# Issuing most DMAs of a three-stage transformer layer from three engines in turn

## The chip, the cores and the metric

The kernel runs on the 8 cores of one Trainium2 chip. Each core computes one of the 8 sequences of the batch, with all weights, and nothing is exchanged between cores. The metric is the device time of the slowest core, in microseconds (us). Times of the profile are those of core 3, the slowest of the profiled execution.

## The reference

One layer on x of shape (8, 4096, 2048): a layer norm, then the sum of x, a linear ("lightning") attention with decay, and a quantized FFN.

```python
xn  = layernorm(x)
# attention: 16 heads of 128, blocks of 256 rows, state kv carried over blocks
qkv = silu(xn @ w_qkv.T);  gate = sigmoid(xn @ w_gate.T)
o_inter = (q * q_decay) @ kv
o_intra = ((q @ k.T) * diag_decay) @ v
kv      = block_decay * kv + (k * k_decay).T @ v
attn    = (gate * rmsnorm(o_inter + o_intra)) @ w_out.T
# FFN: 2048 -> 2 x 5632 -> 2048, inputs rounded to 8-bit levels
x1, x3  = split(quant(xn) @ w13.T)
inner   = rmsnorm(relu(x1)**2 * x3)
ffn     = quant(inner) @ w2.T
out     = x + attn + ffn
```

## The kernel before

The kernel is written as a list of operations (class `Prog`). `Prog.op` adds one operation to an engine with the buffers that it reads and writes; from these the dependencies are worked out, and `Prog.emit` writes each engine's operations in the order of the list, with a wait ahead of each on whatever it depends on. An engine executes its own list in order, so a wait in front of one operation also holds all behind it. A DMA is an operation of the engine that issues it (SP is called `sync`, ScalarE `scalar`, GpSimd `gpsimd`). `dma` (L205) adds one, with the name of a semaphore family; a family belongs to one engine, and `RING` gives the number of semaphores that it uses in turn.

The work of a core runs in these stages:

- Tables of decays (first 150 us).
- Weights: `stage3` and `stage2` (L395 and L417) turn float32 weights into bf16 in DRAM, a chunk of 128 rows at a time: load into one of two buffers `wf32`, cast on GpSimd into one of two buffers `wbufS`, store. The 80 chunks of the attention weights are written first, loaded from SP and stored from GpSimd. The 132 chunks of the FFN weights (`ffn_steps`) are loaded, cast and stored by GpSimd alone; 18 or 19 are written behind each of the first seven attention tiles.
- Layer norm, four groups of 8 chunks of 128 rows: `p2_stats` (L470) loads x from ScalarE and collects sums and extremes; `p2_xform` (L535) loads x again, normalizes on ScalarE, and `p2_tr` (L451) transposes on TensorE, casts on VectorE into one of two buffers `tstg` and stores to `xns` and `xqs` from SP. Stores of the same 512 columns are written as writes of one buffer, so each waits for the one before it.
- Attention, eight tiles of 512 rows (`p3_tile`, L557): 16 loads of `xnT`, half from ScalarE and half from SP; 48 columns of q, k and gate with a 512 KB weight tile each (L573, four buffers `wbuf`, 16 matmuls, one eviction on ScalarE); v in four groups (L590); 32 head blocks (their `ddb` loads are L619); the output projection in four column chunks (L745), evicted by ScalarE through two buffers `aostg` and stored to `aos` from ScalarE. The order of the list is tile 0, its FFN weight chunks, layer-norm group 1, statistics of group 2, tile 1, and so on.
- FFN, eight tiles of 512 rows: `p4_txq` loads `xqT` as `xnT` was; `p4_w13` (L827) runs 44 iterations of two weight tiles from SP (L842) with 16 matmuls each (L846), then on ScalarE Relu, Square (L855) and, after VectorE's product `gat` (L858), Abs into `tmpb` (L870), and on GpSimd the square `sq2` (L861). `p4_quant2_iq` and `p4_iq` quantize (GpSimd L943 and L937, ScalarE L946), `p4_w2` (L956) runs four column chunks of 11 weight tiles from SP (L966, three buffers `wbuf2`). Each chunk ends with four output tiles: loads of `xres` and `aores` from ScalarE, an addition on VectorE (L993), one on GpSimd (L998) and a store from GpSimd (L1001), with two buffers for each.

SP computes nothing. In the list of one iteration of `p4_w13` the two weight loads are written ahead of the operations on the result, and behind all operations of the iteration before; the wait of a load is for the buffer that was used four tiles earlier.

## Time and profile before

| | |
|---|---|
| median of 2 runs | 9989.77 us (9680.84 and 10298.7) |
| the profiled execution | 9684.84 us, its span on core 3 is 9683.3 us |
| TensorE matmul | 6993.5 us, 72% of the span |
| VectorE, ScalarE, GpSimd | 15%, 20% and 19% |
| DMA | 1500.94 MB, mean 155 GB/s |
| DMA queues q1, q0 and q10 | 1057.41, 285.28 and 152.08 MB |
| mean granted TensorE clock, cores | 0.896 to 0.899 |

In the profile PE is TensorE's matmul, PEld its weight load, DVE is VectorE, ACT is ScalarE, POOL is GpSimd and SP is SyncE. A q behind an engine's name (SPq, ACTq) is its sequencer, which issues DMAs. Times of rows count from the start of the span. The layer norm and attention stages end at about 4915 us, the FFN takes the rest.

### The profile page before, as it was taken

Reading aid. Unit: us, or ns where it says so; the run is one execution under the profiler, and the core shown is the slowest. Engines: PE = TensorE matmul, PEld = TensorE weight load, DVE = VectorE, ACT = ScalarE, POOL = GpSimd, SP = SyncE. Lnnn points to the kernel's source line nnn. Section 1 sums busy time; section 2 is a strip of 40 time slices with the busy share of each in tenths; the row PEclk is TensorE's granted clock in tenths of the full one; section 3 lists DMA queues with packets and bytes.
Section 4 is the critical chain, followed back from the end, with each engine's and each line's share of the span. In section 5 each row is a group of like instructions: output and inputs, shape, how many; then the busy total and the mean of one; then the engine's idle time right before and its main releaser. Section 6 shows DMA issues by size and latency. Waiting matters only on the chain.

```text
span 9683.3 us, 96426 instructions; the slowest of 8 cores (9614.5 to 9683.3 us)
## 1 busy us (share of the span) xinstructions
PE 6993.5 (72%) x31350; PEld 3060.8 (32%) x31350; DVE 1500.5 (15%) x2769; ACT 1984.0 (20%) x3232; POOL 1822.7 (19%) x1890
## 2 busy tenths in 40 slices
PE   4001941852948788797888797988969789797897
PEld 3000420321413343343333342333424234242332
DVE  2002122033120220202211010110101101010110
ACT  1002211122221221212212021130212212122121
POOL 1432222220000000000003214131141411414113
PEclk9999965975969899898999998998989899898998
DMA  3877767764434344343343543535435354443534
GB/s 124 284 247 226 263 215 211 261 220 139 136 104 144 118 124 141 115 139 123 120 134 112 163 144 113 163 103 170 146 115 158 109 166 138 128 153 109 165 127 131
DMA packets 829571, 1500.94 MB, mean 155 GB/s; under 512 B 192375, under 2 KB 602266, under 8 KB 793754
## 3 DMA queue, kind: packets, MB, share of 16 engines
q1 hardware_dynamic: 680412, 1057.41, 35.6%
q0 software_dynamic: 60608, 285.28, 8.4%
q10 hardware_dynamic: 88064, 152.08, 5.1%
q8 instruction: 266, 4.36, 0.2%
q14 instruction: 221, 1.81, 0.1%
HBM read 1296.33 MB, written 197.17 MB: 154 GB/s over the span
## 4 chain that ended last, share of the span: by engine, by line
PE 61%; DMA 19%; POOL 8%; DVE 5%; issue 4%; ACT 3%; ACTq 0%; DVEq 0%; SPq 0%; POOLq 0%
PE ps L846 25%; PE ps L577 14%; PE ps L975 10%; PE ps L597 5%; POOL iqs L943 4%; DMA xns<-tstg 4%; PE ps L752 4%; DMA xqs<-tstg 3%; DMA aos<-aostg 2%; POOL iqT L937 2%; DMA xb<-x 2%; DMA out<-ostg 1%; PE ps L833 1%; DMA wgs<-wbufS 1%; DVE qkd L652 1%
## 5 line engine op out<-in xcount | busy, mean ns | idle before, releaser
L846 PE MATMUL ps<-xqT,wbuf 128*128 128x512 bf16 x11264 | 2507.7, 381 | 99.6 <-DMA xqT<-xqs 73.5
L975 PE MATMUL ps<-wbuf,iqT 128*128 128x512 bf16 x5632 | 1414.7, 405 | 518.8 <-DVE ostg L993 238.3
L577 PE MATMUL ps<-xnT,wbuf 128*128 128x512 bf16 x6144 | 1352.2, 384 | 309.0 <-DMA xnT<-xns 293.6
L846 PEld LDWEIGHTS ps<-xqT,wbuf 128*128 128x128 bf16 x11264 | 1079.0, 98 | 1442.0 <-issue 203.1
L861 POOL TENSOR_TENSOR sq<-gat 128x512 bf16<-128x512 bf16 x352 | 365.7, 1039 | 4937.7 <-PE ps L846 4812.6
L975 PEld LDWEIGHTS ps<-wbuf,iqT 128*128 128x128 bf16 x5632 | 546.0, 101 | 1396.1 <-issue 875.0
L577 PEld LDWEIGHTS ps<-xnT,wbuf 128*128 128x128 bf16 x6144 | 606.0, 99 | 1054.3 <-issue 345.0
L752 PE MATMUL ps<-wbuf,aT 128*128 128x512 bf16 x2048 | 542.7, 421 | 200.2 <-ACT aostg L761 167.8
L852 ACT ACTIVATE ascr<-ps 128x512 f32<-128x512 f32 x352 | 210.5, 598 | 2035.0 <-PE ps L846 2035.0
L456 PE MATMUL psBt<-eye,xqb 128*128 128x128 bf16 x512 | 69.8, 304 | 740.8 <-DVE xqb L552 529.0
L858 DVE TENSOR_TENSOR gat<-ascr,ps 128x512 bf16<-128x512 f32 x352 | 242.2, 688 | 1851.9 <-PE ps L846 1829.8
L597 PE MATMUL ps<-wbuf,xnT 128*128 128x512 bf16 x2048 | 468.2, 384 | 28.3 <-ACT v_tok L604 15.1
L870 ACT ACTIVATE tmpb<-gat,nwf_s 128x512 bf16<-128x512 bf16 x352 | 254.8, 724 | 1030.8 <-DVE gat L858 1030.8
L652 DVE TENSOR_TENSOR qkd<-ps,ddb 128x512 bf16<-128x512 f32 x256 | 175.2, 687 | 1778.4 <-PE ps L647 1753.2
L943 POOL TENSOR_TENSOR iqs<-gat,Ub 128x512 f32<-128x512 bf16 x352 | 407.5, 1159 | 167.5 <-DVE Ub L932 140.4
L405 POOL CAST wbufS<-wf 128x2048 bf16<-128x2048 f32 x136 | 257.8, 1895 | 907.3 <-DMA wf<-w 730.2
L993 DVE SCALAR_TENSOR_TENSOR ostg<-ps,qstats,xres 128x512 f32<-128x512 f32 x128 | 93.9, 749 | 1916.0 <-PE ps L975 1026.9
L752 PEld LDWEIGHTS ps<-wbuf,aT 128*128 128x128 bf16 x2048 | 209.3, 106 | 542.1 <-issue 373.4
L946 ACT ACTIVATE u16b<-iqs,cbr,nwf_s 128x512 f16<-128x512 f32 x352 | 287.6, 817 | 445.4 <-POOL iqs L943 445.4
L456 PE MATMUL psBt<-eye,xnb 128*128 128x128 bf16 x512 | 74.3, 301 | 419.7 <-DVE tstg L461 241.1
L461 DVE CAST tstg<-psBt 128x512 bf16<-128x512 f32 x256 | 174.0, 690 | 1239.0 <-DMA xns<-tstg 667.6
L998 POOL TENSOR_TENSOR ostg<-ostg,aores 128x512 f32<-128x512 f32 x128 | 147.9, 1155 | 1055.3 <-DVE ostg L993 1054.5
(154 smaller groups left out, 4288.7 us busy)
## 6 DMA issues: line engine op xcount, KB each, us to landing
wbuf<-w13s SPq DMA_DIRECT2D x704, 512.0 KB, 3.3
wbuf<-w2s SPq DMA_DIRECT2D x352, 512.0 KB, 4.3
wf<-w POOLq DMA_DIRECT2D x88, 1024.0 KB, 8.5
xb<-x ACTq DMA_DIRECT2D x64, 1024.0 KB, 7.3
wbuf<-wqs SPq DMA_DIRECT2D x128, 512.0 KB, 3.4
wbuf<-wks SPq DMA_DIRECT2D x128, 512.0 KB, 3.4
wbuf<-wgs SPq DMA_DIRECT2D x128, 512.0 KB, 3.5
wbuf<-wvs SPq DMA_DIRECT2D x128, 512.0 KB, 3.7
```

Source lines behind the costliest of these rows:

```text
L405: P.op("gpsimd", (lambda c_: lambda e: e.tensor_copy(wbufS[c_ % 2][:, :], wf32[c_ % 2][:, :]))(c), reads=[f32b], writes=[bfb], tag=f"C{key ...
L577: P.op("tensor", (lambda s_, b_, k_, x_: lambda e: e.matmul(ps[b_][:, :], wbuf[s_][:, 128 * k_:128 * (k_ + 1)], x_[:, T * k_:T * (k_ + 1)] ...
L597: P.op("tensor", (lambda k_, s_, ki_, tc_, x_: lambda e: e.matmul(ps[tc_][:, :], x_[:, T * k_ + 128 * tc_:T * k_ + 128 * (tc_ + 1)], wbuf[ ...
L652: P.op("vector", (lambda u_, p_: lambda e: e.tensor_mul(qkd[u_ % 2][:, :], ps[p_][:, 0:2 * BLK], ddb[u_ % 4][:, :]))(u, pqk), reads=[f"ps{ ...
L752: P.op("tensor", (lambda k_, s_, ki_, tc_: lambda e: e.matmul(ps[2 + tc_][:, :], aT[:, T * k_ + 128 * tc_:T * k_ + 128 * (tc_ + 1)], wbuf[ ...
L846: P.op("tensor", (lambda s_, b_, k_: lambda e: e.matmul(ps[b_][:, :], wbuf[s_][:, 128 * k_:128 * (k_ + 1)], xqT[:, T * k_:T * (k_ + 1)], s ...
L858: P.op("vector", (lambda j_, b_, s_: lambda e: e.tensor_mul(gat[:, T * j_:T * (j_ + 1)], a_scr[s_][:, :], ps[b_][:, :]))(jj, b3, asl), rea ...
L861: P.op("gpsimd", (lambda j_, s_: lambda e: e.tensor_mul(sq2[s_][:, :], gat[:, T * j_:T * (j_ + 1)], gat[:, T * j_:T * (j_ + 1)]))(jj, jj % 4),
L870: P.op("scalar", (lambda j_, s_: lambda e: e.activation(tmpb[s_][:, :], gat[:, T * j_:T * (j_ + 1)], AF.Abs, scale=nwf[:, j_:j_ + 1]))(jj, ...
L943: P.op("gpsimd", (lambda j_, sl_: lambda e: e.tensor_mul(iqs[sl_][:, :], gat[:, T * j_:T * (j_ + 1)], Ub[:, :]))(jj, s_), reads=[f"gat:{jj ...
L946: P.op("scalar", (lambda j_, sl_: lambda e: e.activation(u16b[sl_][:, :], iqs[sl_][:, :], AF.Identity, bias=cbr[:, 0:1], scale=nwf[:, j_:j ...
L975: P.op("tensor", (lambda k_, s_, ki_, tc_: lambda e: e.matmul(ps[tc_][:, :], iqT[:, T * k_ + 128 * tc_:T * k_ + 128 * (tc_ + 1)], wbuf2[s_ ...
```

## The change

Of the DMAs of the weights, x, the transposed stores, `xnT`, `xqT`, `ddb`, the weight tiles, `aos`, `xres`, `aores` and the output, each family is issued from SP, ScalarE and GpSimd in turn, by a counter per family (`rdma`). A family then has three sets of semaphores, one for each engine. Only constants, decay tables and the DMA transposes of `Mb` stay where they were. The order of the list is the same, and so are buffers, shapes and compute.

```diff
-    RING = {"c": 1, "wl": 4, "ws": 6, "wst": 6, "xl": 3, "aw": 6, "tr": 4,
-            "rl": 4, "ol": 4, "tb": 1, "tbw": 1, "ao": 2, "wsa": 2, "wla": 4,
-            "trk": 4, "trv": 4, "trs": 4, "w2l": 4, "ddl": 4}
+    ROT_FAMS = {"wla": 2, "ws": 3, "wl": 2, "wst": 3, "w2l": 2, "xl": 2,
+                "tr": 2, "rl": 2, "ao": 2, "aw": 3, "ol": 2, "ddl": 2}
+    ROT_ENGS = ("sync", "scalar", "gpsimd")
+    ROT_SFX = {"sync": "S", "scalar": "A", "gpsimd": "G"}
+    RING = {"c": 1, "tb": 1, "tbw": 1, "trv": 4}
+    for _f, _r in ROT_FAMS.items():
+        for _e in ROT_ENGS:
+            RING[_f + ROT_SFX[_e]] = _r
...
+    rrc = {}
+
+    def rdma(fam, fn, reads, writes, tag=""):
+        i = rrc.get(fam, 0)
+        rrc[fam] = i + 1
+        e = Prog.ROT_ENGS[i % len(Prog.ROT_ENGS)]
+        return P.op(e, fn, reads=reads, writes=writes,
+                    dma=fam + Prog.ROT_SFX[e], tag=tag)
...
-                        dma(lq, ls, (lambda c_: lambda e: e.dma_start(
+                        rdma(lfam, (lambda c_: lambda e: e.dma_start(
                             out=wf32[c_ % 2][:, :], in_=src_ap[c_, :, :]))(c),
...
-                        dma(wq_, ws_, (lambda c_: lambda e: e.dma_start(
+                        rdma("ws", (lambda c_: lambda e: e.dma_start(
...
-                        dma("sync", "aw", (lambda ci_, g_: lambda e: e.dma_start(
+                        rdma("aw", (lambda ci_, g_: lambda e: e.dma_start(
...
-                        dma("scalar", "xl", (lambda ci_, s_: lambda e: e.dma_start(
+                        rdma("xl", (lambda ci_, s_: lambda e: e.dma_start(
...
-                        qq = ("scalar", "tr") if kk % 2 == 0 else ("sync", "trs")
-                        dma(qq[0], qq[1], (lambda t_, k_, b_: lambda e: e.dma_start(
+                        rdma("tr", (lambda t_, k_, b_: lambda e: e.dma_start(
...
-                            dma("sync", "wst", (lambda w_, c_, s_: lambda e: e.dma_start(
+                            rdma("wst", (lambda w_, c_, s_: lambda e: e.dma_start(
...
-                        dma("sync", "ddl", (lambda h_, r_: lambda e: e.dma_start(
+                        rdma("ddl", (lambda h_, r_: lambda e: e.dma_start(
...
-                            dma("scalar", "ao", (lambda t_, tc_, d_, s_: lambda e: e.dma_start(
+                            rdma("ao", (lambda t_, tc_, d_, s_: lambda e: e.dma_start(
...
-                        dma("sync", "wst", (lambda j_, s_: lambda e: e.dma_start(
+                        rdma("wst", (lambda j_, s_: lambda e: e.dma_start(
                             out=wbuf[s_][:, :], in_=w13s[j_, :, :]))(jc, slot),
...
-                        dma("sync", "w2l", (lambda g_, s_, d_: lambda e: e.dma_start(
+                        rdma("w2l", (lambda g_, s_, d_: lambda e: e.dma_start(
...
-                        dma("scalar", "rl", (lambda t_, tc_, d_, s_: lambda e: e.dma_start(
+                        rdma("rl", (lambda t_, tc_, d_, s_: lambda e: e.dma_start(
...
-                        dma("gpsimd", "ol", (lambda t_, tc_, d_, s_: lambda e: e.dma_start(
+                        rdma("ol", (lambda t_, tc_, d_, s_: lambda e: e.dma_start(
```

At the end SP waits for the output stores of all three sets instead of one.

## Rows read from the trace of the kernel before

**Rows 1.** The page's part 4, the chain that ended last, by engine and line.
```profile
PE 61%; DMA 19%; POOL 8%; DVE 5%; issue 4%; ACT 3%; ACTq 0%; DVEq 0%; SPq 0%; POOLq 0%
PE ps L846 25%; PE ps L577 14%; PE ps L975 10%; PE ps L597 5%; POOL iqs L943 4%; DMA xns<-tstg 4%; PE ps L752 4%; DMA xqs<-tstg 3%; DMA aos<-aostg 2%; POOL iqT L937 2%; DMA xb<-x 2%; DMA out<-ostg 1%; PE ps L833 1%; DMA wgs<-wbufS 1%; DVE qkd L652 1%
```

**Rows 2.** Timeline of the up-projection: start, us, instruction, [idle before <-releaser].
```profile
5000.36 7.08 PE L846 MATMUL ps<-xqT,wbuf 128*128 128x512 bf16 x32
...
5007.68 7.08 PE L846 MATMUL ps<-xqT,wbuf 128*128 128x512 bf16 x32
5008.33 0.72 ACT L870 ACTIVATE tmpb<-gat,nwf_s 128x512 bf16<-128x512 bf16 x1 [2.92 <-DVE gat L858]
5008.38 1.04 POOL L861 TENSOR_TENSOR sq<-gat 128x512 bf16<-128x512 bf16 x1 [6.28 <-PE ps L846]
```

**Rows 3.** Line L842, the up-projection's weight loads, 4915 to 5262 us.
```profile
DMA to landing us min/median/max: 3.1/3.3/8.8
```

**Rows 4.** SP's waits, 4915 to 5518: us in total, times, longest.
```profile
SPq L152 <- PE ps L846: 270.2, 84, 5.7
```

**Rows 5.** DMA issues from GpSimd: count, KB each, median us to landing.
```profile
w13s<-wbufS POOLq DMA_DIRECT2D x88, 512.0 KB, 3.8
```

**Rows 6.** Timeline of ScalarE in the q/k/gate columns of an attention tile.
```profile
2401.27 0.60 ACT L583 ACTIVATE qT<-ps 128x512 bf16<-128x512 f32 x1 [2.85 <-PE ps L577]
```

**Rows 7.** Line L573, the weight loads of these columns, 2384 to 2760.
```profile
DMA to landing us min/median/max: 3.3/3.8/4.1
```

**Rows 8.** Timeline of TensorE, two runs of matmuls after a pause.
```profile
1353.32 16.27 PE L752 MATMUL ps<-wbuf,aT 128*128 128x512 bf16 x61 [5.70 <-ACT aostg L761]
...
7302.25 18.07 PE L846 MATMUL ps<-xqT,wbuf 128*128 128x512 bf16 x76 [9.55 <-DMA xqT<-xqs]
```

**Rows 9.** Busy us by stretch: PE, PEld, DVE, ACT, POOL; PEclk, DMA share, GB/s.
```profile
152.00:620.00 468.00, 2.18 (x16) 1.47 (x16) 41.94 (x35) 39.85 (x37) 194.53 (x155) 1.00 0.87 285
620.00:870.00 250.00, 33.84 (x240) 21.50 (x240) 58.69 (x74) 35.28 (x21) 70.03 (x70) 1.00 0.69 213
870.00:945.00 75.00, 3.78 (x8) 0.93 (x8) 30.94 (x29) 24.36 (x25) 14.77 (x15) 1.00 0.78 245
...
1376.00:1650.00 274.00, 36.02 (x256) 22.97 (x256) 55.35 (x74) 41.46 (x24) 66.21 (x66) 0.50 0.67 197
1650.00:1733.00 83.00, 5.59 (x12) 1.48 (x12) 35.04 (x32) 24.36 (x25) 21.81 (x21) 0.50 0.75 252
...
2135.00:2335.00 200.00, 39.41 (x272) 24.32 (x270) 58.14 (x76) 47.82 (x32) 18.66 (x17) 0.51 0.56 161
2335.00:2384.00 49.00, 0.00 (x0) 0.00 (x0) 29.31 (x25) 20.39 (x22) 0.00 (x0) 0.50 0.36 132
...
2760.00:2937.00 177.00, 43.10 (x289) 26.00 (x287) 49.27 (x72) 35.83 (x20) 0.00 (x0) 0.54 0.44 115
```

**Rows 10.** Timeline of GpSimd in the conversion of FFN weights.
```profile
1741.24 1.89 POOL L427 CAST wbufS<-wf 128x2048 bf16<-128x2048 f32 x1 [8.75 <-DMA wf<-w2t]
...
1744.44 0.54 POOL L424 DMA_DIRECT2D wf<-w2t  x1
1753.89 1.89 POOL L427 CAST wbufS<-wf 128x2048 bf16<-128x2048 f32 x1 [8.91 <-DMA wf<-w2t]
```

**Rows 11.** Line L540, x loads of the last layer-norm group, 1 MB each.
```profile
DMA to landing us min/median/max: 5.0/5.7/5.9
```

**Rows 12.** Line L464, transposed stores of the same group.
```profile
DMA to landing us min/median/max: 1.9/1.9/6.2
```

**Rows 13.** Timeline of the end of an FFN tile.
```profile
5512.36 7.50 ACTq L822 DMA_DIRECT2D xqT<-xqs  x8
...
5518.31 9.86 PE L846 MATMUL ps<-xqT,wbuf 128*128 128x512 bf16 x33 [10.30 <-DMA xqT<-xqs]
```

**Rows 14.** Timeline of VectorE at a seam of the down-projection.
```profile
5405.52 1.41 DVE L993 SCALAR_TENSOR_TENSOR ostg<-ps,qstats,xres 128x512 f32<-128x512 f32 x2 [38.45 <-PE ps L975]
...
5415.31 0.75 DVE L993 SCALAR_TENSOR_TENSOR ostg<-ps,qstats,xres 128x512 f32<-128x512 f32 x1 [8.38 <-DMA out<-ostg]
```

More of the change, by code:

```diff
@@ L423, in one @@
                         bfb = f"wbufS:{c % 2}"
-                        dma(lq, ls, (lambda c_: lambda e: e.dma_start(
+                        rdma(lfam, (lambda c_: lambda e: e.dma_start(
                             out=wf32[c_ % 2][:, :], in_=src_ap[128 * c_:128 * (c_ + 1), :]))(c),
@@ L429, in one @@
                             reads=[f32b], writes=[bfb], tag=f"C{key}{c}")
-                        dma(wq_, ws_, (lambda c_: lambda e: e.dma_start(
+                        rdma("ws", (lambda c_: lambda e: e.dma_start(
                             out=dst_ap[:, c_, :, :].rearrange("d p c -> p d c"),
@@ L438, in stage2 @@
                             defer.append((lambda c_: lambda: one(c_))(c))
-                QA = ("sync", "wla", "gpsimd", "ws")
-                stage3(wq_h, wqs, NKC, "wqs", QA)
-                stage3(wk_h, wks, NKC, "wks", QA)
-                stage2(wv_h, wvs, NKC, "wvs", QA)
-                stage3(wg_h, wgs, NKC, "wgs", QA)
-                stage2(wo_h, wos, NKC, "wos", QA)
+                stage3(wq_h, wqs, NKC, "wqs", "wla")
+                stage3(wk_h, wks, NKC, "wks", "wla")
+                stage2(wv_h, wvs, NKC, "wvs", "wla")
+                stage3(wg_h, wgs, NKC, "wgs", "wla")
+                stage2(wo_h, wos, NKC, "wos", "wla")
                 ffn_steps = []
@@ L539, in p2_xform @@
                         xk = f"xb:{slot}"
-                        dma("scalar", "xl", (lambda ci_, s_: lambda e: e.dma_start(
+                        rdma("xl", (lambda ci_, s_: lambda e: e.dma_start(
                             out=xb[s_][:, :], in_=x_h[128 * ci_:128 * (ci_ + 1), :]))(ci, slot),
@@ L820, in p4_txq @@
                 for kk in range(NKC):
[L821 to L822 removed]
+                    rdma("tr", (lambda t_, k_: lambda e: e.dma_start(
                         out=xqT[:, T * k_:T * (k_ + 1)],
@@ L1025, in _ @@
                     P.emit("sync", eng, prog_sems, dma_sems)
-                    r = Prog.RING["ol"]
-                    tot = P.dma_tot["ol"]
-                    for i in range(r):
-                        n_i = tot // r + (1 if i < tot % r else 0)
-                        if n_i:
-                            eng.wait_ge(dma_sems[("ol", i)], 16 * n_i)
+                    for sfx in Prog.ROT_SFX.values():
+                        key = "ol" + sfx
+                        tot = P.dma_tot.get(key, 0)
+                        r = Prog.RING[key]
+                        for i in range(r):
+                            n_i = tot // r + (1 if i < tot % r else 0)
+                            if n_i:
+                                eng.wait_ge(dma_sems[(key, i)], 16 * n_i)
                 @blk.vector
```

17 lines of the change are left out of this document (6 added, 11 removed).

## The prediction

> **What bounds the kernel now.** I read the chain that ended last first. It is mostly TensorE, with DMA second, and its longest line is the FFN up-projection L846 [rows 1]. So I opened the timeline of that loop [rows 2]. Three things are to be seen there. The 32 matmuls of one iteration take 7.08 us and the next 32 start 7.32 us after the first, so no weight load is waited for. Abs on ScalarE (tmpb) and the square on GpSimd (sq) of an iteration start only about 0.9 us after its last matmul, because they need the product that VectorE makes from the finished bank. And both engines wait before that. The weight tiles arrive early because SP has nothing to do but issue them: a tile lands 3.3 us after its issue [rows 3], and in this stretch SP spent 270 us waiting for TensorE to free a buffer [rows 4]. The loads run up to four tiles ahead, and SP's waiting delays nobody.
>
> Rows 13 show what happens where that is not so. At the end of an FFN tile eight of the sixteen xqT loads sit on ScalarE's queue, behind loads of the output stage that wait for VectorE; they go out over 7.5 us and TensorE stands 10.3 us until the last landed.
>
> **What the change does.** It moves no bytes and alters no arithmetic; each load and store goes to SP, ScalarE and GpSimd in turn. The wait ahead of a DMA is executed by the engine that issues it, in program order, so a load on ScalarE or GpSimd now stands behind their compute, and their compute stands behind that load's wait. The Trainium skill (DMA: Bandwidth & Descriptors, Anatomy of one DMA) says that a DMA's semaphore wait happens on the issuing sequencer. By that rule, the trace agrees: SP's 270 us are such waits [rows 4].
>
> **FFN up-projection (+1433).** Three iterations have six loads, two on each queue, in pairs (ScalarE, GpSimd), (SP, ScalarE), (GpSimd, SP). Let E be the last matmul of the iteration before.
> - ScalarE's load is written behind Abs. Abs starts at E+0.9; the DMA needs nothing of it and goes out right after that start, so the tile lands at E+0.9+0.1+3.3=E+4.3.
> - GpSimd's load is written behind the square, which starts at E+0.9 and takes 1.04. I let the DMA wait for its end, since issuing occupies GpSimd for 0.54 [rows 10]: E+2.1. The nearest landing of 512 KB from that queue is 3.8 [rows 5], so E+5.9. If it overlaps the square as ScalarE's does, E+4.9; I take 5.9 and keep 4.9 as the bound.
> - SP's loads stay early.
>
> The old start was E+0.24. First pair: +4.06. Second: the first half (3.5 us) runs, then waits 0.5. Third: +5.66. That is 10.2 per three iterations, 3.4 each; times 352 iterations (8 tiles x 44) it is 1198. In addition the clock falls in pauses to the lower of its two levels, 1.2 GHz (granted 0.50 where TensorE has little to do, [rows 9]), and a run after a pause begins slow: after 5.70 us 61 matmuls took 16.27, after 9.55 us 76 took 18.07 [rows 8]; at 7.08/32=0.221 each they would have taken 13.5 and 16.8, so 2.8 and 1.3 were lost. The new pauses are no longer than these; I take 1.5 for the longer and 0.5 for the shorter, 2.0 per three iterations: 235. Bounds: 0 and 5.4 per three, 0 to 634.
>
> **Attention projections (+514, +57, +80, +52).** ScalarE evicts each of the 48 q/k/gate columns of a tile just after its last matmul, 0.60 of work after 2.85 of waiting [rows 6]. A load on its queue is written behind the eviction of the column before, so it goes out when that column has ended and lands 3.8 later at the median [rows 7]. TensorE needs it at once: about 3.7 lost, for 16 of 48 loads in 8 tiles: 128x3.7=474, and 40 for the clock (0 to 250). GpSimd computes nothing here, so its loads still run ahead. For v only a group whose first weights are ScalarE's suffers: behind four evictions (0.60 each) they land at about 5.4 where the group began at about 1: 11 groups by 4.2, and 11 by 1 where the second weights are its: +57. At 24 seams of the output projection the next weights stand behind aos stores, on every queue now; priced a little under the FFN's seams below, 3.3 each: +80. Tile ends and the ddb loads on ScalarE are an estimate, 6.5 a tile: +52.
>
> **FFN weight conversion (+790, then -253).** Before, GpSimd alone ran this loop in the background (load, cast, store, one chunk in 12.65 us [rows 10]), and nothing of the attention tiles was on its queue. Now GpSimd has the tiles' loads and stores too, and the 132 chunks have DMAs on all three queues, written between one tile and the next layer-norm group. So they run there, with TensorE idle. Pace: from one GpSimd load to the next are three chunks, and on that path lie two loads in series (GpSimd's own cannot go out until the cast before it ends; the next, on another queue, needs the buffer that this one's cast frees) and two casts. A 1 MB load lands in 5.7 alone [rows 11], in about 8.9 beside other traffic (the idle time before the cast, [rows 10]). So 2x(5.7+1.89+0.54)=16.3 to 22.7, 5.4 to 7.6 a chunk; with 7.0 for a load 6.3. 132x6.3=832, less 42 at the edges, where neighbours overlap: +790. What it no longer disturbs comes back [rows 9]: layer-norm groups of 250, 274 and 200 us against 177 for the last (73+97+23), and two groups of statistics of 75 and 83 against 49 (26+34): -253.
>
> **The other early stages (+36, +55, +110).** The first 80 weight chunks take 468 us now [rows 9]; at 6.3 they take 504. The first statistics were read beside them from ScalarE's queue, which is now full of weight DMAs, so they come after, at the 49 to 60 of such a group: +55. In the layer-norm groups the transposed stores wait for one another, 1.9 each [rows 12]. ScalarE, which ran a pass ahead, is now held by its share of them, and an x load (5.7) goes out only after the last store on its queue, with two, one or no stores left to cover it and the pass behind it: 1.5 to 6 uncovered per chunk, I take 3.4 of 32 chunks: +110 (50 to 190).
>
> **FFN down-projection (+215).** At a seam TensorE stands some 11.5 us, until the third and fourth output tiles are read; the third starts 9.8 after the first, held by the first output's store [rows 14]. The last add ends about 3.4 after that start (an estimate: one tile of 0.75 and two adds like the square's 1.04, with their issues), 13.3 after the end. The next weights stand behind the last store or, on GpSimd, behind that add, and land 3.8 to 4.3 later. Two of three seams have their first weights there and lose about 6, the third 0.8: 24x4.4=105. Tile ends: all xqT loads stand behind the stores, about 9 more than the 10.3 now [rows 13]: +70. In the first quarter GpSimd sets the pace and gets four issues of 0.54, and the first weights come later: +40.
>
> **Sum.** 1433+514+57+80+52+790-253+36+55+110+215=3089. The profiled execution took 9684.84 us (span 9683.3, 1.5 around it): 12774, so 12770. Of the two runs shown one agrees with it within 4 us and the other is 6% longer; their median lies between, and the sum is for a run like the profiled one.
>
> **Rivals.**
> - *Spreading only saves issue time.* The bytes and the 16 DMA engines are the same. If transfers can pass the work ahead of them, all that is left is that sixteen xqT or xnT issues at 14 tile ends share three queues instead of two: 7.5 us for eight [rows 13], 2.5 less: 9685-35=9650. Against it: in those rows a load is held by the work ahead of it. It decides if ScalarE's weight load goes out before Abs. Chance 0.05. The Trainium skill (DMA: Bandwidth & Descriptors, Rules for kernel authors) says that spreading DMAs over SP, ScalarE and GpSimd does not help bandwidth and only saves issue time; taken alone it gives this rival's time.
> - *The clock stays low in the up-projection.* If pauses of 4 to 6 us in nearly every iteration keep TensorE at the lower level, 32 matmuls take 14.2: 352x7.08=2492 instead of 235, so 12770+2257=15030. For it: runs after a pause begin slow [rows 8]. Against: within such a run it recovers. 0.10.
> - *The conversion still hides.* If the queues reach the chunks while TensorE is in its tiles, neither term is due: 12770-790+253=12230. Against: every queue has loads and stores at a tile's very end. 0.05.
>
> **How the numbers follow.** The forecast has 0.80. Its own range: low with no clock loss (-275), GpSimd's load at 4.9 (117 of them, -117), chunks at 5.4 (212x0.9=-191), layer norm at 50 (-60): 12130; high with the clock's upper bounds (+399+210), chunks at 7.6 (+276), layer norm at 190 (+80) and 0.5 more landing for 363 late loads (+180): 13920. The case at 12230 lies within; those at 9650 and 15030 stay out with 0.15. With a margin for the terms that I only estimated: 11800 to 14000. A comparison of this kernel tells about 2% from no change: faster 0.01, same 0.04, slower 0.95.
>
> **What would show it.** Right: in the up-projection pauses of about 4 and 5.7 us that end with wbuf<-w13s, from loads issued just behind Abs and the square; among the q/k/gate columns one pause in three; GpSimd's casts between attention tiles with TensorE idle, some 120 us each time; the down-projection nearly as before. Wrong: loads of ScalarE and GpSimd landing ahead of TensorE, casts beside matmuls, or matmuls at the lower clock throughout.

## The result and the profile after

The kernel after takes 14266.78 us at the median of 11 runs (13955.75 to 14450.71), the kernel before, run beside it, 10121.35 us (10 runs, 9671.02 to 10637.22). The ratio is 1.443, with a 95% interval of 1.440 to 1.446. The profiled execution spans 13975.1 us on core 3, where before it was 9683.3: 4292 us more, where the sum of the prediction had 3089. In some executions the cores of one die (four of the eight) are granted a lower clock than the others, whatever the kernel: the medians above hold such executions, the ratio leaves them out, and the stage times below are read, but for e2 and e7, on a core of the other die.

The chain of work that ended last, by engine and by line (before: [rows 1]):

```profile
PE 45%; DMA 33%; POOL 7%; issue 6%; DVE 6%; ACT 3%; ACTq 1%; POOLq 0%; DVEq 0%; SPq 0%
PE ps L854 18%; PE ps L586 12%; DMA wbuf<-w13s 10%; PE ps L983 7%; PE ps L606 3%; DMA wf<-w 3%; POOL iqs L951 3%; PE ps L761 3%; DMA xb<-x 2%; DVE gat L866 2%; DMA xres<-x 2%; DMA xns<-tstg 1%; POOL iqT L945 1%; DMA wf<-w2t 1%; DMA xqs<-tstg 1%
```

DMA went from 19 to 33% of the chain, and the up-projection's weight tiles (wbuf<-w13s), which held 6 us of it before, hold 10% of a longer span. The lines of the kernel after are 8 to 10 higher: L850 is the load that was L842, L854 the matmul that was L846, L586 that of q, k and gate.

Timeline of the up-projection (before: [rows 2]); columns are start, us, instruction, idle before and what ended it:

```profile
7324.20 3.61 PE L854 MATMUL ps<-xqT,wbuf 128*128 128x512 bf16 x16 [2.34 <-DMA wbuf<-w13s]
...
7333.49 8.86 PE L854 MATMUL ps<-xqT,wbuf 128*128 128x512 bf16 x32 [5.37 <-DMA wbuf<-w13s]
...
7343.24 0.72 ACT L878 ACTIVATE tmpb<-gat,nwf_s 128x512 bf16<-128x512 bf16 x1 [2.93 <-DVE gat L866]
7343.29 1.03 POOL L869 TENSOR_TENSOR sq<-gat 128x512 bf16<-128x512 bf16 x1 [12.96 <-DVE gat L866]
7343.36 0.33 ACTq L850 DMA_DIRECT2D wbuf<-w13s  x1
...
7344.28 0.59 POOL L850 DMA_DIRECT2D wbuf<-w13s  x1
7346.87 8.75 PE L854 MATMUL ps<-xqT,wbuf 128*128 128x512 bf16 x32 [4.22 <-DMA wbuf<-w13s]
```

Three things are to be seen. ScalarE's load goes out at 7343.36, 0.12 us after Abs has started; GpSimd's at 7344.28, when the square that it stands behind (7343.29 plus 1.03) has ended. TensorE waits 4.2 us for the one, 5.4 us for the other, and 2.3 us in the middle of the pair that SP and ScalarE load. And 32 matmuls take 8.8 us where they took 7.08.

Landing of these loads by issuing queue: count, KB each, median us from issue to landing (before, from SP: [rows 3]):

```profile
wbuf<-w13s ACTq DMA_DIRECT2D x235, 512.0 KB, 4.0
wbuf<-w13s POOLq DMA_DIRECT2D x235, 512.0 KB, 4.3
wbuf<-w13s SPq DMA_DIRECT2D x234, 512.0 KB, 3.3
```

Timeline in the q, k and gate columns (before: [rows 6]):

```profile
4672.25 0.60 ACT L592 ACTIVATE gateT<-ps 128x512 bf16<-128x512 f32 x1 [2.85 <-PE ps L586]
4672.38 0.33 ACTq L582 DMA_DIRECT2D wbuf<-wgs  x1
...
4675.94 13.28 PE L586 MATMUL ps<-xnT,wbuf 128*128 128x512 bf16 x48 [3.84 <-DMA wbuf<-wgs]
```

One load in three is ScalarE's. It goes out when the eviction ahead of it has begun, TensorE waits 3.84 us for it, and then runs the 48 matmuls of three columns.

GpSimd's last cast of the FFN weights' conversion, and the stretch between two attention tiles by busy us of each engine (PE, PEld, DVE, ACT, POOL), granted clock, DMA share and GB/s (before: [rows 9, 10]):

```profile
6368.55 1.89 POOL L438 CAST wbufS<-wf 128x2048 bf16<-128x2048 f32 x1 [5.52 <-DMA wf<-w2t]
```
```profile
4943.00:5082.00 139.00, 0.33 (x3) 0.10 (x1) 0.00 (x0) 2.08 (x4) 45.72 (x37) 0.52 0.71 240
```

In 139 us TensorE does next to nothing, and GpSimd casts. In the kernel before the last of these casts was over by 2203 us:

```profile
2200.96 1.89 POOL L427 CAST wbufS<-wf 128x2048 bf16<-128x2048 f32 x1 [6.39 <-DMA wf<-w2t]
```

So the conversion had run far ahead of the attention tiles. Now its last chunk comes just ahead of the last tile.

A seam of the down-projection, where VectorE reads the four output tiles (before: [rows 14]):

```profile
7587.87 0.75 DVE L1001 SCALAR_TENSOR_TENSOR ostg<-ps,qstats,xres 128x512 f32<-128x512 f32 x1 [91.69 <-PE ps L983]
7588.77 1.15 POOL L1006 TENSOR_TENSOR ostg<-ostg,aores 128x512 f32<-128x512 f32 x1 [4.44 <-DVE ostg L1001]
7589.86 0.60 POOL L991 DMA_DIRECT2D xres<-x  x1
...
7593.53 0.75 DVE L1001 SCALAR_TENSOR_TENSOR ostg<-ps,qstats,xres 128x512 f32<-128x512 f32 x1 [4.91 <-DMA xres<-x]
...
7601.23 1.41 DVE L1001 SCALAR_TENSOR_TENSOR ostg<-ps,qstats,xres 128x512 f32<-128x512 f32 x2 [6.95 <-DMA xres<-x]
...
7605.54 0.78 POOL L974 DMA_DIRECT2D wbuf<-w2s  x1
...
7606.17 0.37 SPq L974 DMA_DIRECT2D wbuf<-w2s  x1
7612.54 2.72 PE L983 MATMUL ps<-wbuf,iqT 128*128 128x512 bf16 x6 [24.20 <-DMA wbuf<-w2s]
```

The load of the second output tile's input stands behind GpSimd's add of the first, the third's behind a store; the next weights stand behind the last add and the last store, and TensorE is idle for 24 us.

By stage, from the first to the last matmul of the stage in each tile, summed over the eight tiles (us, core 3 in both):

| stage | before | after | more | predicted |
|---|---|---|---|---|
| up to the first q product | 938.8 | 1059.8 | 121 | 91 and a quarter of layer norm's 110, less 99 of the 253 |
| q, k, gate | 1362.4 | 2205.3 | 843 | 514 |
| v | 496.5 | 551.4 | 55 | 57 |
| output projection | 723.5 | 824.4 | 101 | 80 |
| between attention tiles (7) | 814.6 | 1718.3 | 904 | 790, less 154 of the 253, + the rest of layer norm, + 45 of the 52 |
| up-projection | 2589.7 | 4419.8 | 1830 | 1433 |
| down-projection and tile ends | 1970.5 | 2398.4 | 428 | 215 |

The rest (+10) lies in the attention heads (-23), ahead of each down-projection (+19), where the FFN starts (+7) and behind the last product (+7). Of the 253 that the prediction gives back, 99 belong to the first row, since the first group of the layer norm and the statistics behind it lie ahead of the first q product [rows 9].

### The profile page after: what moved, and what is told of

Its sections match the earlier page's. It is cut to its first block, busy times and chain, and to the rows that moved or that the text cites. A ratio compares the mean times of both kernels' runs of the same rounds, so it can differ in the third digit from the quotient of the medians.

```text
span 13975.1 us, 98805 instructions; the slowest of 8 cores (13917.9 to 13975.1 us)
## 1 busy us (share of the span) xinstructions
PE 7759.3 (56%) x31350; PEld 3246.8 (23%) x31350; DVE 1481.3 (11%) x2769; ACT 1984.0 (14%) x3232; POOL 2234.0 (16%) x2568
## 4 chain that ended last, share of the span: by engine, by line
PE 45%; DMA 33%; POOL 7%; issue 6%; DVE 6%; ACT 3%; ACTq 1%; POOLq 0%; DVEq 0%; SPq 0%
PE ps L854 18%; PE ps L586 12%; DMA wbuf<-w13s 10%; PE ps L983 7%; PE ps L606 3%; DMA wf<-w 3%; POOL iqs L951 3%; PE ps L761 3%; DMA xb<-x 2%; DVE gat L866 2%; DMA xres<-x 2%; DMA xns<-tstg 1%; POOL iqT L945 1%; DMA wf<-w2t 1%; DMA xqs<-tstg 1%
## 5 line engine op out<-in xcount | busy, mean ns | idle before, releaser
L854 PE MATMUL ps<-xqT,wbuf 128*128 128x512 bf16 x11264 | 2946.6, 426 | 1611.1 <-DMA wbuf<-w13s 1498.8
L586 PE MATMUL ps<-xnT,wbuf 128*128 128x512 bf16 x6144 | 1716.1, 451 | 1278.5 <-DMA wbuf<-wqs 866.9
L854 PEld LDWEIGHTS ps<-xqT,wbuf 128*128 128x128 bf16 x11264 | 1173.8, 107 | 3312.4 <-issue 2347.3
L586 PEld LDWEIGHTS ps<-xnT,wbuf 128*128 128x128 bf16 x6144 | 680.5, 112 | 2313.2 <-issue 1831.0
L466 PEld LDWEIGHTS psBt<-eye,xnb 128*128 128x128 bf16 x512 | 47.1, 132 | 1440.6 <-issue 1440.6
L606 PEld LDWEIGHTS ps<-wbuf,xnT 128*128 128x128 bf16 x2048 | 203.6, 100 | 357.0 <-issue 144.7
```

The costliest lines, as they stand in the source:

```text
L586: P.op("tensor", (lambda s_, b_, k_, x_: lambda e: e.matmul(ps[b_][:, :], wbuf[s_][:, 128 * k_:128 * (k_ + 1)], x_[:, T * k_:T * (k_ + 1)] ...
L606: P.op("tensor", (lambda k_, s_, ki_, tc_, x_: lambda e: e.matmul(ps[tc_][:, :], x_[:, T * k_ + 128 * tc_:T * k_ + 128 * (tc_ + 1)], wbuf[ ...
L854: P.op("tensor", (lambda s_, b_, k_: lambda e: e.matmul(ps[b_][:, :], wbuf[s_][:, 128 * k_:128 * (k_ + 1)], xqT[:, T * k_:T * (k_ + 1)], s ...
```

## The experiments

The theory: a load on a compute engine's queue stands behind that engine's work; what is lost is the wait, TensorE's clock behind it, and, where the work behind the load is itself a load for somebody else, the order of whole stages. Each run below takes one part of it.

### The up-projection alone (e1)

```diff
 # kernel before
+            "w1S": 3, "w1A": 3, "w1G": 3}
+    ROT = (("sync", "w1S"), ("scalar", "w1A"), ("gpsimd", "w1G"))
...
-                        dma("sync", "wst", (lambda j_, s_: lambda e: e.dma_start(
+                        w1n[0] += 1
+                        dma(*Prog.ROT[w1n[0] % 3], (lambda j_, s_: lambda e: e.dma_start(
                             out=wbuf[s_][:, :], in_=w13s[j_, :, :]))(jc, slot),
```

> The kernel before with one family changed: the weight loads of the up-projection go in turn to SP, ScalarE and GpSimd, as in the kernel after; all else is on the queues it had. Theory (a load on a compute engine's in-order queue goes out only when the work written ahead of it there has run, so two loads of three start late and TensorE stands): the up-projection shows the same three pauses per three iterations as in the kernel after (about 4.2, 2.3 and 5.4 us) and the same slower 32 matmuls (about 8.8 us for 7.1), which is +1830 us over the whole kernel and about 11,500 us; every other stage keeps its time of before. Rival (the up-projection of the kernel after is slow because of the other families that share the queues with it, or because its tile starts late): clearly less than half of +1830, under 10,600 us. Rival (three queues only save issue time): about 9,650 us.

Core 4 spans 11532.0 us. The up-projection takes 4422.8 us (after: 4419.8), q, k and gate 1352.9, the stretches between tiles 802, the down-projection and tile ends 2011, all within 41 us of before. The pauses and the slow products are those of the kernel after:

```profile
7505.19 3.61 PE L851 MATMUL ps<-xqT,wbuf 128*128 128x512 bf16 x16 [2.02 <-DMA wbuf<-w13s]
...
7515.00 8.45 PE L851 MATMUL ps<-xqT,wbuf 128*128 128x512 bf16 x32 [5.88 <-DMA wbuf<-w13s]
...
7528.00 8.75 PE L851 MATMUL ps<-xqT,wbuf 128*128 128x512 bf16 x32 [4.25 <-DMA wbuf<-w13s]
```

The up-projection's loss is its own; no other family is needed for it. This also settles the first rival: if spreading only saved issue time, this kernel would stand near 9650.

### The same queues, the loads written earlier (e2)

```diff
 # kernel after, up-projection (q, k, gate alike: two columns ahead)
-                        rdma("wst", (lambda j_, s_: lambda e: e.dma_start(
-                            out=wbuf[s_][:, :], in_=w13s[j_, :, :]))(jc, slot),
...
+                    for ja in ([0, 1] if jj == 0 else [jj + 1]):
+                        if ja < NJ2:
+                            for ha, jca in enumerate([ja, ja + NJ2]):
+                                sa = (2 * ja + ha) % NWB
+                                rdma("wst", (lambda j_, s_: lambda e: e.dma_start(
+                                    out=wbuf[s_][:, :], in_=w13s[j_, :, :]))(jca, sa),
...
```

> The kernel after, every load on the same engine and in the same turn, but written earlier: the up-projection's two loads one iteration ahead, those of the q, k and gate products two columns ahead, so that the same load stands in its engine's queue in front of the work of the iteration that it used to stand behind. Theory (what costs is the place in the in-order queue, not the engine nor the three queues): the pauses of the up-projection (+1830 us) and of q, k and gate (+843 us) go for the most part, and the kernel comes to about 11,300 us; what stays is the conversion between the tiles (+914) and the down-projection (+452). Rival (the transfers themselves are slower on these queues, or the loads are held by buffers that come free late): the three pauses stay and the time stays near 13,975 us.

The slowest core (0) spans 12026.1 us, core 5 11756.8. On core 5 the up-projection takes 2673.8 us in place of 4419.8, and its timeline is that of before:

```profile
8006.66 7.08 PE L864 MATMUL ps<-xqT,wbuf 128*128 128x512 bf16 x32
...
8013.98 7.08 PE L864 MATMUL ps<-xqT,wbuf 128*128 128x512 bf16 x32
```

In q, k and gate the pauses are gone on all cores: at most three of over 1 us, where the kernel after has 126. Cores 0, 1, 6 and 7 also show the old time there (core 6: 167 to 170 us a tile, 1345.9 in all; before 1362.4), but not in the up-projection (2983.9 on core 6). On cores 2 to 5 it is the other way round: core 5 ran q, k and gate without a pause at a granted clock of 0.81 (TensorE was busy in all of the 180 us from 4800), 203 us a tile in most, and 1649.0 in all. That, with 115 us more in v and the output projection and 84 in the up-projection, is about the distance from 11,300. Both parts of the theory hold, on different cores; e9 below shows them on one. Engine, number of queues and bytes are those of the kernel after, so it is the place in the queue that costs.

### The conversion's own queue back (e3), and GpSimd's queue cleared for it (e5)

```diff
 # e3: kernel after; loads and stores of the FFN chunks
-                        rdma(lfam, ...)
+                        (dma if defer is not None else rdma)(*(("gpsimd", "wlX") if defer is not None else (lfam,)), ...)
-                        rdma("ws", ...)
+                        (dma if defer is not None else rdma)(*(("gpsimd", "wsX") if defer is not None else ("ws",)), ...)
 # e5: e3, and in the stages up to the output projection wst, ddl, tr, aw, xl and ao go by
+    def edma(fam, fn, reads, writes, tag=""):
+        i = rrc.get(fam, 0)
+        rrc[fam] = i + 1
+        e = "scalar" if i % 3 == 1 else "sync"
```

> The kernel after with one part undone: loads and stores of the FFN weights' conversion (the chunks that are worked off between the tiles) are on GpSimd's queue alone again, as before; all other families stay in turn over three queues. Theory (the conversion is exposed because GpSimd's own weight loads of the early stages stand behind its chunk loads and stores, and TensorE waits for them; putting the chunks back does not take those loads off GpSimd): the conversion still runs between the tiles, with one queue in place of three at the pace of some 9.5 us a chunk and not 6.3, so about 14,400 us. Rival (the conversion was exposed because its own transfers were spread): it lies beside attention again as before, +914 us go, about 13,070 us.

> The kernel after with GpSimd's queue cleared for the FFN conversion: the conversion's loads and stores are on GpSimd alone, and GpSimd's turns in the families of layer norm, q, k, gate, v, attention and the output projection go to SP (so these go in turn to SP, ScalarE, SP); up-projection, down-projection and the output stage stay in turn over three. Theory (the conversion is worked off between the tiles because GpSimd's turn in the next tile's loads is written behind the conversion's chunks): the conversion lies beside the attention part again, the stretch from the end of the output projection to the next q product falls from about 139 to some 10 us in the last four seams (it was 10 before), about -900 us with up to 250 us given back to contention, so 13,100 to 13,350 us. Rival (the conversion is slow because three queues share the DMA engines, or DVE's and ScalarE's own chunks hold it): the stretches stay near 139 us or, as one queue alone gave 200 us there, near 200 us.

In e3 (core 4, 14325.4 us) three of the last four stretches between tiles are 195 to 208 us, not 139, with GpSimd's load, cast and store one after the other and TensorE idle. In the fourth (18 us) the conversion falls into the next tile's q, k and gate, which take 465 us in place of some 275. From cast to cast a chunk takes 9.4 to 10.2 us on average (after: 5.9 to 6.3); these lines are one of them:

```profile
5161.74 0.54 POOL L421 DMA_DIRECT2D w13s<-wbufS  x1 [0.55 <-POOL wbufS L418]
5162.27 0.53 POOL L415 DMA_DIRECT2D wf<-w  x1
5168.44 1.89 POOL L418 CAST wbufS<-wf 128x2048 bf16<-128x2048 f32 x1 [5.64 <-DMA wf<-w]
```

That is close to the 14,400 of the theory. In e5 (core 0, 13309.6 us, as the theory had it) that stretch is 19 to 22 us, and the last FFN cast is where it was before:

```profile
2225.60 1.90 POOL L448 CAST wbufS<-wf 128x2048 bf16<-128x2048 f32 x1 [9.49 <-DMA wf<-w2t]
```

So putting the conversion's own transfers back does not hide it, and spreading them makes the exposed chunks faster. What e5 adds is a GpSimd queue without the tiles' loads. In the kernel after these stand on the queue of the one engine that worked ahead of the tiles: GpSimd can't start tile t+1's chunks before it has issued tile t+1's weight loads, and these wait for TensorE. No run clears that queue and leaves the chunks spread, so whether the spreading alone would also expose them is not shown. All stretches between tiles together go from 1718.3 to 938.7; before they were 814.6.

### The clock's share (e4)

```diff
 # kernel after, end of an iteration of the up-projection
+                    nfill = {0: 0, 1: 18, 2: 23}[rrc["wst"] % 3] if jj < NJ2 - 1 else 0
+                    for _ in range(nfill):
+                        P.op("tensor", lambda e: e.matmul(
+                            ps[5][:, :], eye[:, :], xqT[:, 0:T], start=True, stop=True), ...)
```

> The kernel after with matmuls added whose result nobody reads (18 of 128x512 where the next pair of loads starts with ScalarE, 23 where it starts with GpSimd), written where TensorE pauses in the up-projection; the loads and their queues are unchanged. Theory (each pause of 4 us and more leaves the next 32 matmuls at a lower granted clock, 8.8 us for 7.1, which is 3.45 us per three iterations on top of the pauses themselves): the pauses are filled, the 32 matmuls take 7.1 us, the loads come when they came, and the period of three iterations falls from 37.6 to about 34.2 us; over the kernel about -400 us, some 13,570 us. Rival (the period is set by the loop of loads, buffers and drains and not by the clock; a faster product only waits longer): the period stays at 37.6 us and the time at 13,975 us or above it by what the added matmuls overrun.

The slowest core (7) spans 13583.8 us, 391 less than the kernel after. On core 4 the up-projection takes 4012.8 us (-407; on core 7 4072.6) although TensorE does more. Its timeline, and the same kind of stretch in both kernels by busy us, with the granted clock behind POOL's column; first e4, then the kernel after (before: 1.00 in all of 150 us, with TensorE busy throughout):

```profile
7823.73 4.06 PE L877 MATMUL ps<-xqT,eye 128*128 128x512 bf16 x18
7828.12 7.07 PE L854 MATMUL ps<-xqT,wbuf 128*128 128x512 bf16 x32 [0.33 <-DMA wbuf<-w13s]
...
7840.95 3.61 PE L854 MATMUL ps<-xqT,wbuf 128*128 128x512 bf16 x16 [1.90 <-DMA wbuf<-w13s]
```
```profile
7820.00:7970.00 150.00, 139.59 (x627) 58.90 (x625) 15.17 (x26) 26.55 (x41) 18.43 (x22) 1.00 0.29 95
```
```profile
7301.00:7451.00 150.00, 102.09 (x395) 40.43 (x393) 13.97 (x24) 23.44 (x36) 16.78 (x20) 0.87 0.26 84
```

The loads land no earlier, the 32 matmuls take 7.07 again, and the period of three iterations is 33.9 us here (7828.12 to 7862.01, the start of the next such product) and 34.2 on average, the value expected. Without the added matmuls the mean granted clock of the stretch is 0.87, between its levels of 1.2 and 2.4 GHz; with them it is 1.00, the upper one.

### The output stage (e6)

```diff
 # kernel after
-                        rdma("rl", ...)          # xres and aores
+                        dma("scalar", "rl", ...)
...
-                        rdma("ol", ...)          # output stores
+                        dma("gpsimd", "ol", ...)
```

> The kernel after with the output stage's queues undone: loads of the residual inputs on ScalarE, stores of the output on GpSimd, as before; all else in turn over three queues. Theory (the seam between two output chunks and the end of a tile cost more because the loads for the third and fourth output tile stand behind adds on GpSimd and stores on SP, which strings the four out, and the next weight loads stand behind them): most of +452 us of the down-projection and the tile ends comes back, 13,600 to 13,700 us. Rival (the down-projection's cost is its own weight loads in turn over three queues, behind quantization's work on ScalarE and GpSimd): the down-projection stays at about 2,200 us for eight tiles, and the time within 100 us of 13,975.

On core 6 (13663.1 us) the down-projection takes 1993.0 us and the tile ends 132.9 (after: 2199.6 and 198.8; before: 1900.1 and 70.4): 273 of 428 come back, and 155 stay. Some 60 of what stays is to be seen at one seam in three, where the first of the next weights is GpSimd's. It still goes out behind GpSimd's last add and store, and TensorE stands 17.8 to 18.7 us at these eight seams, where a seam of before costs it some 11; the other seams cost within 3 us of that:

```profile
7559.44 0.55 POOL L1009 DMA_DIRECT2D out<-ostg  x1 [0.56 <-POOL ostg L1006]
7560.01 0.77 POOL L974 DMA_DIRECT2D wbuf<-w2s  x1
...
7564.57 1.44 PE L983 MATMUL ps<-wbuf,iqT 128*128 128x512 bf16 x3 [18.72 <-DMA wbuf<-w2s]
```

### Two loads at once (e7 and e8)

```diff
 # kernel after
-                            out=wbuf[s_][:, :], in_=w13s[j_, :, :]))(jc, slot),
...
+                        nc_ = 256 if rrc["wst"] % 3 == 0 else D        # SP's turn
...
+                            out=wbuf[s_][:, 0:n_], in_=w13s[j_, :, 0:n_]))(jc, slot, nc_),
```

> The kernel after with SP's loads of the up-projection cut to an eighth (256 of 2048 columns; the other columns are left out, so those products take old weights). Theory (in the pair that SP and ScalarE load, ScalarE's load lands after 4.7 us in place of 3.3 because SP's next load of the same size moves in the same microseconds): with SP's load short, ScalarE's lands in about 3.3 us, the pause in the middle of that pair falls from 2.34 to about 1 us, and the up-projection is some 150 us shorter, about 13,820 us. Rival (4.7 us is what a load that ScalarE issues takes, whatever else moves): the pause stays at 2.3 us and the time at 13,975 us.

> The kernel with SP's loads of the up-projection cut to an eighth, once more (the other seven eighths are left out, so those products take old weights). In its first run ScalarE's load landed after 3.2 us and the pause in the middle of the pair fell from 2.34 to about 0.6 us, but the period of three iterations stayed at 37.5 us, since the two products behind the long pauses took 9.4 to 9.8 us and not 8.8. Theory A (that chip's clock was low throughout that run): in a run with a clock of 0.80 the products take 8.8 us and the period falls to some 36 us, the up-projection by about 190 us. Theory B (a shorter pause is given back by a lower clock): the products stay at 9.4 us and more and the period at 37.5 us.

The pair in which SP's next load goes out a microsecond ahead of ScalarE's, first in the kernel after, then in e8 (core 4), where SP's load is an eighth:

```profile
7355.70 0.32 SPq L850 DMA_DIRECT2D wbuf<-w13s  x1
7355.86 3.63 PE L854 MATMUL ps<-xqT,wbuf 128*128 128x512 bf16 x16
7356.64 0.33 ACTq L850 DMA_DIRECT2D wbuf<-w13s  x1
7361.36 0.81 PE L854 MATMUL ps<-xqT,wbuf 128*128 128x512 bf16 x3 [1.87 <-DMA wbuf<-w13s]
```
```profile
8074.35 0.32 SPq L851 DMA_DIRECT2D wbuf<-w13s  x1
8074.51 3.63 PE L855 MATMUL ps<-xqT,wbuf 128*128 128x512 bf16 x16
8075.29 0.33 ACTq L851 DMA_DIRECT2D wbuf<-w13s  x1
8079.26 1.02 PE L855 MATMUL ps<-xqT,wbuf 128*128 128x512 bf16 x4 [1.12 <-DMA wbuf<-w13s]
```

From ScalarE's issue to TensorE's start it is 4.72 us in the one and 3.97 in the other. Over the whole kernel after (core 3) the 112 loads that ScalarE issues within 2 us behind one of SP's, 0.9 at the median, land after 4.6 us at the median, its other 123 after 3.3; in e8 (core 4) both kinds land after 3.3. That half of the theory holds. The other half does not: the up-projection takes 4403.2 us (-17; -18 to -57 on the other cores), where 190 were expected. On core 0 the pause in the middle falls from 2.0 to 0.75 us on average, and the 32 matmuls behind the two long pauses take 9.3 and 9.6 us, where they took 8.8 and 8.9; the 16 on either side of the short pause still take 3.6 us. In 150 us of core 4's up-projection (8050 to 8200) the mean granted clock is 0.83, in those of the kernel after shown under e4 0.87. e7 showed the same, with 9.4 to 9.8 at a clock of 0.75 to 0.77 on all cores, and a period of 37.5 us. So theory B is nearer: a pause that becomes shorter is here given back by the clock. Why the clock does so is open; e4 only shows that it stays up when the long pauses are filled.

### All parts together (e9)

The edit is e2, e5 and e6 in one kernel.

> The kernel after with three parts of the loss closed together, the families still in turn: the loads of the up-projection and of q, k and gate are written an iteration (two columns) earlier; the conversion is on GpSimd alone and GpSimd's turns in the early stages go to SP; the output stage's loads and stores are on ScalarE and GpSimd as before. Theory (the loss is the sum of separate causes, each measured alone): 13,975 less 1746 (up-projection), 840 (q, k, gate), 780 (conversion) and 273 (output stage), about 10,340 us. Rival (the causes share time, so that closing one gives room that another takes): clearly over that, 10,800 us or more.

The slowest core (6) spans 10446.8 us. There q, k and gate take 1387.9, the up-projection 2637.8, the stretches between tiles 959.9, and the down-projection with tile ends 2116.9. The separate causes add up: their sum was 3639, and of 4292 us 3528 are gone, with the loads of the up-projection and the down-projection still on three queues and the early families on two. Of the 763 that stay, 201 lie ahead of the first q product, 145 between tiles, 172 in v and the output projection, 146 in the down-projection and tile ends, and 74 in the up-projection and q, k and gate.

### A version that beats both (b1 and b2)

Both start from the kernel before and leave the queues of the weights alone.

```diff
 # b1 (and b2): output stage four deep, in memory that the conversion no longer uses
-            xres = [sb3(f"xres{i}", [128, 512], F32) for i in range(2)]
+            xres = [wf32[0][:, 512 * i:512 * (i + 1)] for i in range(4)]   # ostg, aores alike
...
-                        sl = tc % 2
+                        sl = tc
...
-                    qq = ("scalar", "tr") if kk % 2 == 0 else ("sync", "trs")    # xqT
+                    qq = ("sync", "trs")     # b1: written ahead of p4_quant2_iq; b2: in p4_w2, behind the first chunk
 # b2 alone, p4_iq (iqs and u16b four deep, i3 two blocks behind)
-                    P.op("gpsimd", (lambda j_, sl_: lambda e: e.tensor_scalar(
+                    P.op("vector", (lambda j_, sl_: lambda e: e.tensor_scalar(
...
-                    P.op("gpsimd", (lambda j_, sl_: lambda e: e.tensor_mul(
+                    P.op("gpsimd" if jj % 2 else "vector", (lambda j_, sl_: lambda e: e.tensor_mul(
```

> The kernel before, queues as they were, with the buffers of the output stage four deep in place of two (they lie in memory that the conversion no longer uses) and the loads of the next tile's up-projection input all on SP, written ahead of the end of the tile before. Theory (in the output stage the third and fourth output tile wait for a store and a load to free one of two buffers, which leaves TensorE idle about 11.5 us at each of 32 seams and 10 us at each tile's end): seams fall to about 3 us and tile ends vanish, -300 us, 9,300 to 9,450 us against 9,684. Rival (the seam is set by the drains and adds themselves, and the tile's end by quantization): within 2% of before.

> The kernel before with the output stage's buffers four deep, the next tile's up-projection input loaded on SP behind the first output chunk's weights, and the quantization of the product's input shared out: its last step on VectorE, its first by turns on VectorE and GpSimd, through four buffers in place of two. Theory (the first output chunk of each tile is set by GpSimd, 1.16 + 0.62 us and the gaps between them, 1.94 us for each of 44 blocks, where TensorE needs 0.9): the first chunk falls from about 85 to 45 us, which with the seams and tile ends gives some -500 us, 9,150 to 9,250 us against 9,684. Rival (ScalarE's 0.81 us step, or VectorE and GpSimd disturbing each other, keeps the first chunk near 80 us): about 9,400 us.

b1 takes 9498.86 and 9505.56 us where the kernel before, on the same chip, took 9647.18: 1.5% less, half of what was expected and within the 2% of the rival. On core 7 the tile ends are gone (2.6 us for seven), as this line of the up-projection's first product shows,

```profile
5446.90 20.88 PE L846 MATMUL ps<-xqT,wbuf 128*128 128x512 bf16 x96 [0.36 <-DVE wf L993]
```

and the down-projection takes 1763.5 us, 137 less. But one seam of three did not shrink: the second of a tile's four chunks still takes 48 to 51 us, where the third and fourth take 40 to 46 (before: all three some 50). And its start came 6 us later in seven of eight tiles (29 us behind the up-projection, not 23): the xqT loads stood ahead of its weights on SP, the very fault that this study is about.

b2 takes 9152.34 to 9157.19 us in three runs, the kernel before beside it 9662.37: 5.3% less, within what was expected (from one run of before, so without an interval). The down-projection takes 1458.5 us on core 7, and its start is back at 23 us. In the first output chunk a pair of blocks takes 1.97 us, where one block took 1.94:

```profile
5233.20 0.68 DVE L943 TENSOR_TENSOR iqs<-gat,Ub 128x512 f32<-128x512 bf16 x1
5233.66 1.24 POOL L943 TENSOR_TENSOR iqs<-gat,Ub 128x512 f32<-128x512 bf16 x1 [0.73 <-ACT u16b L946]
5233.80 1.45 DVE L937 TENSOR_SCALAR iqT<-u16b 128x512 bf16<-128x512 f16 x2
...
5235.17 0.68 DVE L943 TENSOR_TENSOR iqs<-gat,Ub 128x512 f32<-128x512 bf16 x1
```

## Why the prediction was wrong, step by step

The sign and the mechanism were right: loads go out just behind Abs and the square, one pause in three columns, casts between the tiles with TensorE idle, no matmuls at the lower clock throughout. The sum was 1200 us short, and the median lies above the range. Four parts of it were mis-sized.

- **Clock behind a pause.** This is the step that failed most. It was read from two runs of 61 and 76 matmuls [rows 8], bounded at 5.4 per three iterations, and then set low: 2.0 in the up-projection, 40 us in all for q, k and gate. Measured, the two long pauses cost 1.67 and 1.78 us (8.75 and 8.86 for 32 matmuls), 3.45 per three iterations, and the pauses in q, k and gate 2.8 us each (13.28 for 48 matmuls, at 168 us a tile 10.5): 128 of them are 355 us, not 40, and over the bound of 250. With that the term of 514 becomes 829; 843 was measured. e4 shows for the up-projection that it is the clock; in q, k and gate the granted clock of a tile's 273 us (4426 to 4699) is 0.80, where it was 0.98 before (4518 to 4687). The rows at hand said 2.8 for one pause of 5.70; the small value was chosen because new pauses "are no longer than these". Nor did they say when the clock falls: [rows 9] have 0.50 in the later stretches, but 1.00 in the first three, where TensorE had as little to do.
- **The pair of SP and ScalarE.** The pause in its middle was set at 0.5 and was 1.87 to 2.34. A landing of 3.3 was taken from rows where SP's loads are the only traffic on their way at that moment [rows 3]; here SP's next load starts 0.9 us ahead of ScalarE's, which then takes 4.6 at the median. e7 and e8 show that this is what makes it late. With 1.2 to 1.7 us more of pauses (11.5 to 11.9, for 10.2) and 1.45 more of clock per three iterations the period becomes 36.8 to 37.3 where 34.2 was worked out; measured, 4419.8 us over 352 iterations, it is 37.7.
- **Down-projection and tile ends.** 215 was worked out, and 428 came, with 19 more ahead of it. The step kept the third output tile 9.8 us behind the first and only put the next weights behind the last add. But the loads of xres and aores are spread too, and stand behind the same adds and stores: the third tile is read 13.4 us after the first, and the next weights follow at 17.7 us. That was a step left out, since by the prediction's own rule every load and store on a queue stands behind the work ahead of it. e6 shows it: 273 us come back when these loads and the output stores are put back (the two were not tried apart). So the sign "the down-projection nearly as before" did not come.
- **The conversion and the layer norm.** The pace between tiles was right (6.3 us a chunk taken, 5.9 to 6.3 from cast to cast), and e5 shows that the cause was, too. But the 80 chunks of the attention weights take 7.3 us each, not 6.3: their last cast comes 113 us later than before, where 36 were worked out. And the layer-norm groups were mis-sized: all four take 191 to 199 us on TensorE, 50 to 58 above the 141 of the last group of before, which nothing disturbed, where 110 for the four was 28 each. The part up to the first q product was to grow by 20 (the 118 of its row less 99) and grew by 121; the weights and the one group there make up 99 of the 101 missing. The stretches between tiles were to grow by about 763 (790 less 154, with 82 of the 110 and 45 of the 52) and grew by 904. Three groups lie there, so some 80 of the 141 missing are theirs; where the rest went no run tells.

Right or nearly so: the pauses behind Abs (4.22 us for 4.06) and behind the square (5.37 for 5.66), those of q, k and gate (3.84 for 3.7), v (55 us in all for 57) and the output projection (101 for 80). The guess that GpSimd's load waits for the end of the square and ScalarE's only for the start of Abs was right on both counts.

The rivals: that spreading only saves issue time fell with e1. The Trainium skill (DMA: Bandwidth & Descriptors, Rules for kernel authors) gives it as the one gain of spreading; the traces here show no such gain, and a cost of 1849 us on one family alone (11532.0 on core 4, against 9683.3). That the conversion still hides fell with the last cast at 6368 us. That the clock stays low throughout the up-projection fell too: of its 2257 us more some 170 came there (1.45 for each of 117 periods). Another 315 came in q, k and gate, of which it did not speak.

The range ended at 14000. Eight of the eleven runs lie above it; the lowest three (13955.75 to 13980.48) lie inside by luck, since the worked-out upper end was 13920 and only the margin for terms that were estimated took it to 14000. The range was built by adding the upper bounds of single terms around the sum; the step that was left out (the output stage) had no bound in it, and the clock behind the pauses of q, k and gate went over its own.

## What to carry to other kernels

Before a load is moved to another engine, read what stands ahead of it in that engine's program, what that work waits for, and which work that engine does ahead of the others: a queue that runs ahead (SP here, and GpSimd in the conversion) was worth more here than a second and third queue. If loads must be on compute engines, write them an iteration earlier; that alone gave back nearly all of it in the up-projection. Price a pause of TensorE with the slow matmuls behind it, and never price one pause alone: one that is shortened may be given back by the clock.

## What was not expected of the hardware

- A pause of 3.8 us in each 17 us costs 2.8 us more in the 48 matmuls behind it, and a shorter pause in one place made the matmuls behind other pauses slower (8.8 and 8.9 to 9.3 and 9.6 us for 32, e8), at a mean granted clock (0.83, after: 0.87) between the levels of 1.2 and 2.4 GHz.
- A load of 512 KB that ScalarE issues 0.9 us behind one of SP's lands after 4.6 us at the median instead of 3.3; with SP's at 64 KB it is 3.3 again.
- GpSimd holds VectorE up in b2's quantization: the step from f16 to bf16 takes VectorE 0.29 us alone and 1.25 us when GpSimd's product has begun before it, on tiles of the same 128x512:

```profile
5228.07 0.29 DVE L937 TENSOR_SCALAR iqT<-u16b 128x512 bf16<-128x512 f16 x1 [0.41 <-ACT u16b L946]
...
5239.58 1.24 POOL L943 TENSOR_TENSOR iqs<-gat,Ub 128x512 f32<-128x512 bf16 x1 [0.74 <-ACT u16b L946]
5239.72 1.25 DVE L937 TENSOR_SCALAR iqT<-u16b 128x512 bf16<-128x512 f16 x1
```
